# Routing rows to their experts chunk by chunk, beside the logits, and scattering finished rows to the output

## The diff under test

`choose_logits` now does the routing of the chunk before while it computes a chunk (`route`, `rank`, `rows_known`), and scatters each chunk's rows to `sorted_d` as soon as their places are known. A place is now the expert's number times 3200 plus the row's rank in it, so it needs no totals. The scattered row is 268 numbers wide: the row with its residual, mean, reciprocal deviation, token and eight differences of logits. `slots`, after the last chunk, turns the totals into a list of rows for each of the 32 tiles; places past an expert's end repeat its last row. `sorted_experts` gathers its tiles by that list (GpSimd, three buffers), normalises, computes the probability, adds bias and residual, and scatters finished rows to the output, each scatter after the one before it has landed. `dispatch` and `combine` are gone. `sorted_d` grows to 8 x 3200 rows, and is filled with zeros during `top2_ffn`, in 25 stores, instead of at the start. Loops over chunks in both blocks are written out.

```diff
+MEAN, RSTD, TOKEN, DIFF = D, D + 1, D + 2, D + 3
+ROW = D + 4 + NE
...
-    sorted_d = nc.dram_tensor("sorted_d", (ST * P, D + 1), F32).ap()
-    y_d = nc.dram_tensor("y_d", (NP + ST * P, D), F32).ap()
+    sorted_d = nc.dram_tensor("sorted_d", (NE * NP, ROW), F32).ap()
...
+                for w in range(NT):
+                    n = P if w < NT - 1 else LAST
+                    if w % U == 0:
+                        pool.wait_ge(s_pos, w // U + 1)
+                    nc.gpsimd.indirect_dma_start(
+                        out=sorted_d, out_offset=bass.IndirectOffsetOnAxis(ap=pos_i[0:n, w:w + 1], axis=0),
+                        in_=agg[0:n, w, :], in_offset=None).then_inc(s_put, 16)
+                pool.wait_ge(s_put, 16 * NT)
...
+                    to = bank[7][:, 0:U * NE]
+                    nc.tensor.matmul(to, before[:, :], sel[:, c * U:(c + 1) * U, :].rearrange("p u e -> p (u e)"),
+                                     start=True, stop=False)
+                    nc.tensor.matmul(to, ones[:, :], before_row[:, c * U:(c + 1) * U, :].rearrange("p u e -> p (u e)"),
+                                     start=False, stop=True).then_inc(s_rank, 1)
 
                 def chunk(c, first, last_chunk):
                     for i in range(NH):
@@ -1994,8 +2034,12 @@
                             logits(c, i - LAG, first)
...
+                for c in range(IT):
+                    chunk(c, c == 0, c == IT - 1)
                 for i in range(NH - LAG, NH):
                     logits(IT - 1, i, False)
                 turn_logits(IT - 1)
+                rank(IT - 1)
+                nc.tensor.matmul(bank[6][:, 0:NE], ones[:, :], before_row[:, NT, :], start=True, stop=True)\
+                    .then_inc(s_tot, 1)
...
-                    row = x_all[:, ds(c * U + u, 1), :]
-                    link(nc.vector.scalar_tensor_tensor(out=row, in0=late["agg"][:, ds(c * U + u, 1), :], scalar=0.0,
-                                                        in1=row, op0=ALU.max, op1=ALU.add))
-                    dve.sem_inc(s_dve_turn, 1)
-                    link(nc.vector.bn_stats(st[:, u, :], row.rearrange("p a d -> p (a d)")))
+                    row = agg[:, c * U + u, 0:D]
+                    link(nc.vector.scalar_tensor_tensor(out=row, in0=row, scalar=0.0, in1=x_all[:, c * U + u, :],
+                                                        op0=ALU.max, op1=ALU.add))
+                    link(nc.vector.bn_stats(st[:, u, :], row))
...
                 def keep_stats(c):
                     link(nc.vector.tensor_tensor(rs[:, :], rs[:, :], valid[:, ds(c * U, U)], ALU.mult))
-                    nc.vector.tensor_copy(mean[:, ds(c * U, U)], mv[:, :])
-                    nc.vector.tensor_scalar(rstd[:, ds(c * U, U)], rs[:, :], 1.0, None, ALU.mult)
+                    nc.vector.tensor_copy(agg[:, c * U:(c + 1) * U, MEAN], mv[:, :])
+                    nc.vector.tensor_copy(agg[:, c * U:(c + 1) * U, RSTD], rs[:, :])
...
+                def route(c, part):
+
+                    tile = slice(c * U, (c + 1) * U)
+                    if part == 0:
+                        dve.wait_ge(s_c, c + 2)
+                        link(nc.vector.tensor_reduce(best[:, :], logit[:, tile, :], AX.X, ALU.max))
...
+                    elif part == 2:
+                        link(nc.vector.tensor_tensor(sel[:, tile, :], work[:, :, :],
+                                                     first[:, :, None].to_broadcast(CHUNK), ALU.is_equal))
...
+                    else:
+                        for w in range(c * U, (c + 1) * U):
+                            link(nc.vector.tensor_tensor(before_row[:, w + 1, :], before_row[:, w, :], sel[:, w, :],
+                                                         ALU.add))
+                        dve.sem_inc(s_sel, 1)
+
+                def rows_known(c):
+                    tile = slice(c * U, (c + 1) * U)
+                    dve.wait_ge(s_rank, c + 1)
+                    link(nc.vector.tensor_tensor(work[:, :, :], bank[7][:, 0:U * NE].rearrange("p (u e) -> p u e", u=U),
+                                                 part_of[:, None, :].to_broadcast(CHUNK), ALU.add))
+                    link(nc.vector.tensor_tensor(work[:, :, :], work[:, :, :], sel[:, tile, :], ALU.mult))
+                    link(nc.vector.tensor_reduce(row_f[:, :], work[:, :, :], AX.X, ALU.add))
+                    nc.vector.tensor_copy(pos_i[:, tile], row_f[:, :]).then_inc(s_pos, 1)
...
+                def slots():
+
+                    ALLS = [P, ST, NE]
+                    dve.wait_ge(s_tot, 1)
+                    link(nc.vector.tensor_copy(tot[:, :], bank[6][:, 0:NE]))
...
+                    nc.vector.tensor_copy(slot_i[:, :], row_s[:, :])
+                    link(nc.vector.tensor_tensor(of_e2[0:1, :, :], of_e[0:1, :, :],
+                                                 iota_row[0:1, None, 0:NE].to_broadcast([1, ST, NE]), ALU.mult))
+                    link(nc.vector.tensor_reduce(lim_s[0:1, :], of_e2[0:1, :, :], AX.X, ALU.add))
+                    nc.vector.tensor_copy(expert_i[:, :], lim_s[0:1, :])
...
+                        if i == RANKED_AT and c >= 2:
+                            rows_known(c - 2)
                         if i == TURN_AT + 2 and not first:
                             add_logits(c - 1)
+                        route_at = LAST_ROUTE_AT if last_chunk else ROUTE_AT
+                        if i in route_at and not first:
+                            route(c - 1, route_at.index(i))
+                        if i == LAST_RANK_AT and last_chunk:
+                            rows_known(c - 1)
...
+                for part in range(4):
+                    route(IT - 1, part)
+                rows_known(IT - 1)
+                slots()
...
+        SLOTS = 3
+        xs = own("se_rows", [P, SLOTS, SC, ROW])
...
-                for i in range(2):
-                    sp.dma_start(xs[:, i, :, :], rows_in[i]).then_inc(s_in[i], 16)
                 sp.dma_start(bd_s[:, :, :], bd.partition_broadcast(P)).then_inc(s_bd, 16)
...
-                        if turn is not None and f % 2 == 0:
-                            transpose_tile(c + 1, f // 2, turn, 1 - i, False)
...
+                            transpose_tile(c + 1, f // 2)
+
...
             @block.scalar
             def _(act):
-                def chunk(c, first):
+                for c in range(CN):
                     for f in range(K1):
...
+                    for u in range(SC):
+                        rows_there(act, c, u)
+                    if c >= 2:
+
+                        act.wait_ge(s_p, 2 * (c - 1))
+                    nc.scalar.activation(ex[:, c % 2, :, :], xs[:, c % SLOTS, :, DIFF:DIFF + NE], ACT.Exp)\
+                        .then_inc(s_e, 1)
...
+                def normalised(c):
+                    s = c % SLOTS
+                    for u in range(SC):
+                        rows_there(dve, c, u)
+                        if c > 0:
+
+                            dve.wait_ge(s_T, (c - 1) * SC + u + 1)
+                        nc.vector.tensor_scalar(xn_s[:, u, :], xs[:, s, u, 0:D], xs[:, s, u, MEAN:MEAN + 1],
...
-                def finish(c, first):
+                def finish(c):
+                    dve.wait_ge(s_e, c + 1)
+                    if c > 0:
...
+                    dve.wait_ge(s_p, 2 * c + 2)
                     for u in range(SC):
...
+                                                bank[4 + u % 2][:, 0:D], ALU.add).then_inc(s_b, 1)
+                        dve.wait_ge(s_b, c * SC + u + 1)
+                        nc.vector.scalar_tensor_tensor(out=yo[:, u, :], in0=yo[:, u, :], scalar=prob[:, u:u + 1],
+                                                       in1=xs[:, c % SLOTS, u, 0:D], op0=ALU.mult, op1=ALU.add)\
+                            .then_inc(s_r, 1)
...
+                for c in range(CN):
+                    if c + 1 < CN:
+                        split(c + 1)
+                    if c + 2 < CN:
+                        normalised(c + 2)
+                    finish(c)
...
+                def gather(c):
+                    for u in range(SC):
+                        n = c * SC + u
+                        nc.gpsimd.indirect_dma_start(
+                            out=xs[:, c % SLOTS, u, :], out_offset=None, in_=sorted_d,
+                            in_offset=bass.IndirectOffsetOnAxis(ap=slot_i[:, n:n + 1], axis=0),
+                        ).then_inc(s_in[c % SLOTS][u], 16)
+
+                for c in range(SLOTS):
+                    gather(c)
+                for c in range(CN):
+                    pool.wait_ge(s_tok, c + 1)
+                    for u in range(SC):
+                        pool.wait_ge(s_r, c * SC + u + 1)
+                        if c > 0 or u > 0:
+
+                            pool.wait_ge(s_st[u - 1], 16 * (c + (1 if u else 0)))
+                        nc.gpsimd.indirect_dma_start(
```

(176 more changed lines are left out.)

265 lines of the change are left out of this document (80 added, 185 removed).

## The program it belongs to

```python
# x: rows after the first two layers; agg: the relational sum
x = x + relu(agg)
xf = layernorm(x)
H = gelu(xf @ W1 + b1)                    # 256 -> 1024
probs = softmax(H @ Wg + bg)              # 8 experts
assign = argmax(probs)
for e in range(8):
    y = H @ Wd[e] + bd[e]                 # 1024 -> 256
    out = out + where(assign == e, probs[:, e:e+1] * y, 0.0)
x = x + out
```

## Where the time went without the edit

| what | us |
|---|---|
| median of 3 runs | 1756.95 (1752.32 to 1757.51) |
| the profiled execution, its own time | 1758.97 |
| its span in the profile | 1757.2 |

### One profiled run, no edit

The page is one execution under the profiler, slowest core; times in us unless marked ns, Lnnn a source line. Parts: engine busy times, 40 slices in busy tenths (PEclk is TensorE's granted clock), DMA queues, the critical chain, the costliest instruction groups (busy, mean ns, idle before and its releaser), DMA issues. The chain is left out here.

```text
span 1757.2 us, 25021 instructions
## 1 busy us (share of the span) xinstructions
PE 1382.8 (79%) x7336; PEld 1177.7 (67%) x7337; DVE 878.9 (50%) x2701; ACT 397.4 (23%) x820; POOL 730.2 (42%) x758
## 2 busy tenths in 40 slices
PE   1699989865998879998989837777776990599992
PEld 0589989842987758877767726665655880488882
DVE  6955676655699863222212225565647755221212
ACT  2133333314321222212112100000005770121220
POOL 0777777723000000065777767777751004111110
PEclk9899999987999979999999969999987995699996
DMA  6545333311000035599999967888750001211004
GB/s 181 167 119 161 114 100 104 102 36 48 1 1 0 0 126 192 198 319 354 340 377 367 356 238 249 261 261 249 219 173 12 1 1 54 92 37 45 30 21 158
DMA packets 146562, 257.58 MB, mean 147 GB/s; under 512 B 22043, under 2 KB 83377, under 8 KB 146284
## 3 DMA queue, kind: packets, MB, share of 16 engines
q0 software_dynamic: 34416, 93.44, 17.4%
q1 hardware_dynamic: 62274, 86.39, 14.3%
q10 hardware_dynamic: 49722, 75.98, 12.0%
HBM read 146.45 MB, written 109.28 MB: 146 GB/s over the span
## 5 line engine op out<-in xcount | busy, mean ns | idle before, releaser
L1731 POOL DMA_INDIRECT p_early_rows<-rel_d,srcrel_i x208 | 199.5, 959 | 414.9 <-ACTq L1790 336.9
L637 POOL DMA_INDIRECT hT<-xn_d,src_i x240 | 244.8, 1020 | 114.8 <-issue 68.8
L1222 PE MATMUL bank<-hT,sum_onehot 128*128 128x256 f32 x832 | 206.8, 406 | 84.3 <-DMA hT<-rel_d,srcrel_i 49.4
L1222 PEld LDWEIGHTS bank<-hT,sum_onehot 128*128 128x128 f32 x832 | 163.3, 202 | 127.8 <-DMA hT<-rel_d,srcrel_i 62.0
L1159 POOL DMA_INDIRECT hT<-rel_d,srcrel_i x208 | 204.0, 981 | 73.9 <-issue 56.4
L246 PE MATMUL bank<-p_w_h,xTh 128*128 128x512 f32 x500 | 203.5, 407 | 32.6 <-DVE hT L1869 17.7
L1869 DVE COPY hT<-bank 128x512 f32<-128x512 f32 x125 | 86.4, 692 | 270.5 <-DMA rel_d<-hT 183.9
L247 PE MATMUL bank<-p_w_l,xTh 128*128 128x512 f32 x500 | 199.1, 398 | 0.0
L248 PE MATMUL bank<-p_w_h,xTl 128*128 128x512 f32 x500 | 198.7, 397 | 0.0
L980 PE MATMUL bank<-sum_onehot,hT 128*128 128x128 f32 x960 | 145.1, 288 | 23.0 <-DMA hT<-xn_d,src_i 19.4
L980 PEld LDWEIGHTS bank<-sum_onehot,hT 128*128 128x128 f32 x960 | 135.8, 202 | 29.3 <-DMA hT<-xn_d,src_i 23.0
(11 more groups left out here) (410 smaller groups left out, 2512.5 us busy)
## 6 DMA issues: line engine op xcount, KB each, us to landing
rel_d<-hT ACTq DMA_DIRECT2D x240, 256.0 KB, 5.0
early_d<-p_early_rows SPq DMA_DIRECT2D x52, 512.0 KB, 6.2
hT<-early_d SPq DMA_DIRECT2D x52, 512.0 KB, 4.3
wd_s<-in_L_ffn_Wd SPq DMA_DIRECT2D x8, 1024.0 KB, 7.6
p_w_raw<-in_L_gnn_weight ACTq DMA_DIRECT2D x20, 256.0 KB, 4.2
sorted_d<-zeros SPq DMA_DIRECT2D x8, 514.0 KB, 3.3
se_rows<-sorted_d SPq DMA_DIRECT2D x8, 514.0 KB, 3.8
hT<-xn_d,src_i POOLq DMA_INDIRECT x240
```

Source lines behind the costliest of these rows:

```text
L637: nc.gpsimd.indirect_dma_start(out=ring[:, n % RING, j, :], out_offset=None, in_=xn_d, in_offset=bass.IndirectOffsetOnAxis(ap=src_i[:, j, ...
L1222: last = nc.tensor.matmul(bank[b][:, 0:D], onehot[:, slot, k, :], row, start=(k == 0), stop=(k == CLASSES - 1))
L1731: nc.gpsimd.indirect_dma_start(out=rows[:, i, n, :].bitcast(I32), out_offset=None, in_=rel_rows, in_offset=bass.IndirectOffsetOnAxis(ap=sr ...
```

## On the chip

The edit saved 3.0% of the run time.

The changed kernel takes 1702.45 us (median of 4 runs, 1701.85 to 1704.59) beside 1756.83 us for the kernel before in the same comparison. The ratio is 0.9697, with a 95% interval of 0.9683 to 0.971. The prediction was 1702 us with a range of 1690 to 1724. The profiled execution's own time is 1701.85 us, its span 1700.1 us, 57.1 us less than the span before.

A forecast was written before the change was run, and what follows sets the result against it. The prediction took the kernel as a chain of blocks with two stretches leaving TensorE idle, before the experts and at the tail: 1757 - 35 - 26 + 5 = 1701 us; it predicted 1702 us, range 1690 to 1724.

The forecast's parts named there:

- The gap between the last logits and the experts: Last logits to first expert transpose, TensorE idle: about 26 us in place of 61, a gain of 35 us.
- The tail: From TensorE's end to the span's end: one bias, sum and scatter with landing, about 6 us for 32, gain 26.
- VectorE beside the logits: Logits block: some 15 more small VectorE operations per chunk, about 3 us each chunk; 5 us charged for all chunks.
- The larger fill with zeros: Top-2 block, DMA engines idle: 27.4 MB, about 176 us one at a time; charged nothing likeliest, up to 25 us worst.
- Gathers behind serial scatters, the way to end slower: Expert block: queued gathers hold VectorE, 7 us in each of eight chunks; with zeros 20 us over, about 1775 us.

## Review

### Why the prediction was right, point by point

The main cause of the gain is that two stretches in which TensorE waited were shortened, and what went from them was mostly DMA traffic that stood in a row. With the 25 scatters to the experts' list held back until the routing was done, and everything else as changed, the kernel lost 24 us (ratio to the kernel before 0.9834 in place of 0.9697). With the finished rows sent through memory once more before the output, it lost 24 us as well (0.9833). With both it lost 49 us and was within 0.23% of the kernel before (0.9977).

- **The gap between the last logits and the experts.** The prediction put the idle stretch at 61 us before and 26 after, a gain of 35. To the first transpose it is 24.6 us, and to the first hidden product the gap fell from 65.3 to 30.4 us, by 34.9. That the 35 was met so closely is in part luck: the 61 ended at the first transpose, while the 26 also counted transposing four tiles. With one end for both, at the first hidden product, each is over 4 us larger, and the two slips cancel. Its parts, from the two timelines: routing of one chunk and its places, 5.1 us in place of 18.2; five scatters in place of 25, 7.0 us from the first issue to the end of the last in place of 32.1; landing, block change and loading, 12.5 in place of 10.9; transposing the first four tiles, 5.8 in place of 4.2. Of the 1.6 us that landing, block change and loading grew by, 0.7 lie ahead of the first load or gather and 0.9 behind it, where a tile is now normalised before it is transposed; the transposing grew by 1.6 too, with four tiles that come as four gathers 1.25 us apart and are normalised one by one. No run took these apart. The scatters' part, 25.1 us in the timelines, is the one that a run of its own confirmed (the gap grew by 25.5 when they were held back).
- **The tail.** The prediction left 6 us of 32, a gain of 26. It is 11.05 us, and the gain 21.4. This is the term that was mis-sized: the sum stopped at the landing of the last scatter. That scatter is issued at 1691.49, 2.4 us after TensorE's end: 1.1 us for bias and sum, and 1.35 more in which it also waits for the scatter before it, until 1690.72. From its issue 8.6 us pass to the end of the span. Of those the scatter's own issue and landing are about 3 us (2.88 from its issue to the next one's release, in the chain of waits below); the rest, about 5.7, is the end of the block and of the program. The kernel before had such a rest too: from the issue of its last store at 1750.80 us to the end of its span it was 6.4 us.
- **VectorE beside the logits.** The prediction charged 5 us for some 15 more small operations per chunk. The block went from 122.55 to 124.79 us, so 2.2. Most of the operations on 128x40 numbers take 0.20 us each, and VectorE rose only from 16.12 to 17.05 busy us in one 20 us stretch. What the prediction did not name is that TensorE itself is held: before it folds a chunk's logits it now waits for the places of the chunk before, three times, 2.1 us in total. Against that, its waits for normalised rows in the same stretch (1365 to 1440 us) fell from 5.1 to 1.3 us. And its granted clock fell once more than before: it was 1.00 from 1352 to 1440 us before, while in the changed kernel it was 0.50, the lower of its two levels (1.2 GHz), in 1386 to 1388 us and 0.64 in the next 2 us. Just ahead of that, TensorE had been busy 3.18 of the 4 us from 1380 to 1384, and one of the three waits had ended at 1384.21. (The rows stand below the list.) With the scatters held back it fell in the same place, so the scatters are not the cause. No run took the waits and the clock apart.
- **The larger fill with zeros.** The prediction charged nothing in the likeliest case and up to 25 us in the worst; one store at a time it reckoned 176 us. (A KB of the page is 1024 bytes, so 514 KB in 3.3 us are 159.5 GB/s, and the 27.4 MB 172 us.) The 25 stores together ran at 422 GB/s and were done by about 500 us, a hundred before the block's end. That block, `top2_ffn`, begins earlier than 480 us: its first product is at 432.43 us, and at 435.16 in the kernel before. From the first product of that block to the first of the next it is 193.9 us (194.2 before): the fill costs nothing.
- **Gathers behind serial scatters, the way to end slower.** It did not come about. After its first chunk, TensorE's waits in the expert block are none, and it is 100.00 us busy of 100. The scatters do wait for each other, each 3.65 us after the last, while a tile's output takes TensorE 3.45 us; so GpSimd falls behind within a chunk and catches up while the next hidden layer is computed.

The rows on the logits block: one wait of the changed kernel (who waited for whom, us in total, times, longest), then the busy times from 1382 to 1394 us in the changed kernel and, last, in the kernel before:

```profile
PE bank L2017 <- DVE srcrel_i L2184: 2.1, 3, 0.8
...
1382.00:1394.00 12.00, 11.21 (x67) 9.77 (x66) 9.30 (x42) 6.48 (x15) 4.97 (x5) 0.86 0.16 57
...
1382.00:1394.00 12.00, 11.71 (x81) 10.31 (x80) 9.50 (x31) 8.72 (x21) 0.00 (x0) 1.00 0.00 1
```

A mean granted clock of 0.86 over 12 us is about 3.4 us at the lower level, which at half speed is up to 1.7 us of work: an estimate from these rows. With the scatters held back the same stretch also has 0.86.

The waits of TensorE in the expert block of the changed kernel (who waited for whom, us in total, times, longest):

```profile
PE bank L2317 <- DVE se_xn L2385: 20.3, 1, 20.3
PE bank L2317 <- DVE se_xT_l L2402: 2.3, 1, 2.3
PE bank L246 <- DVE se_xT_l L2402: 1.0, 1, 1.0
```

Each of them happened once, at the start of the block. The chain of waits of the same kernel at its end shows the serial scatters (start, us, what):

```profile
1684.20 2.89 DMA out<-se_out,se_token
...
1687.85 2.88 DMA out<-se_out,se_token
...
1691.49 0.96 POOL out L2457
```

The total came out within 1 us of the forecast by luck, because errors of a few us lay on both sides: the tail was 4.6 us too hopeful, the charge for the logits 2.8 too high, the expert block's work on TensorE grew by 1.2 us that the prediction did not have, and the part of the kernel ahead of the logits, which the change hardly touches, was 4.2 us shorter in the profiled execution. That last part is not the change's, as far as the runs show: putting the old fill with zeros back did not lengthen the kernel (ratio 0.9667), and the same code reached its routing sum at 411.7 and at 416.8 us in two profiles.

What stays open: why the block change after the scatters of the finished rows is 8.7 us long with the round trip put back (in both kernels that have it), and was 5.6 before; and how the 4 us that remain when both parts are undone are made up. The timelines give 13.1 us for the shorter routing, less 3.2 for the gathers, 2.2 for the logits, 1.2 for the expert block and 3 for that block change, which is about 3.5, but no run took these apart.

### What to carry to other kernels

Where one engine idles between two blocks, look for a series of transfers issued one by one: their number times the spacing (here 1.27 us) is the price, and all but the last chunk's can go beside the work that produces them if a row's place needs no totals. A round trip through memory costs its loads, its stores and a block change, even when the arithmetic in it is nearly free (about 1 us of the old tail's 32 here, by two profiles). When you price a tail, go to the end of the span: landing of the last transfer and the end of the program belong to it. And when you compare a stretch before and after, end both at the same event.

### What the runs showed of the hardware

The fill with zeros moved 27.4 MB in stores of 1072 KB at 422 GB/s with the DMA engines fully busy, while single stores of 514 KB had landed after 3.3 us, which is 159.5 GB/s. Read from one store, the rate in bulk was too low by a factor of 2.6. The Trainium skill, in "DMA: Bandwidth & Descriptors", section "Specifications", gives 435 GB/s as the ceiling of the path to SBUF, which the trace agrees with, and about 358 GB/s as the limit of memory per core, from 716 GB/s shared by two cores, which this trace exceeds; for this kernel, which runs on one core, the measurement decides.

A scatter of 128 rows to the output landed 2.4 us after its issue in the median, and 2.88 us pass before the next one that waits for it can go on. The Trainium skill, in "DMA: Bandwidth & Descriptors", section "Anatomy of one DMA", has a fixed cost of about 2.0 us for a transfer issued by GpSimd, however small; the trace agrees with its 2.4 us for 128 KB.

The same gathers in the same code took 1011 ns each in the profile of one kernel and 1028 in that of another; over 240 of them that is 4 us, as much as the smaller terms of this study. A difference of that size ahead of a change is better not explained from two traces.
